# Adding the routed experts' results to their tokens' rows by accumulating indirect transfers instead of a store and gathers

**Trace summary.** How to read it: one execution, slowest core, us unless ns; L and a number is a source line. 1 busy time by engine, 2 the same in 40 slices (tenths; PEclk the granted TensorE clock), 3 DMA queues, 4 the chain that set the end, 5 groups by cost and what they waited for, 6 DMA issues and landing times.

```text
span 1619.6 us, 23394 instructions; the slowest of 8 cores (1592.4 to 1619.6 us)
## 1 busy us (share of the span) xinstructions
PE 1143.0 (71%) x6467; PEld 538.6 (33%) x6591; DVE 748.2 (46%) x1659; ACT 528.9 (33%) x1241; POOL 292.5 (18%) x329
## 2 busy tenths in 40 slices
PE   0393988989863564555599999826999996278763
PEld 0141434444331122222244444413555553033221
DVE  4030766767674545445356531101333332047667
ACT  0120646555463142332311111202555552112112
POOL 2002111111000111111122020251222221043331
PEclk9995999999996776767799999967999999589897
DMA  9959997868504961322299635398777778979995
GB/s 148 142 82 136 135 113 133 136 115 122 105 2 115 182 183 53 113 76 85 104 148 164 114 73 104 66 162 210 236 231 237 227 219 154 229 235 322 319 309 211
DMA packets 140360, 253.08 MB, mean 156 GB/s; under 512 B 28288, under 2 KB 80256, under 8 KB 139216
## 3 DMA queue, kind: packets, MB, share of 16 engines
q0 software_dynamic: 70672, 141.30, 49.2%
q1 hardware_dynamic: 69568, 110.27, 21.6%
HBM read 259.12 MB, written 74.97 MB: 206 GB/s over the span
## 4 chain that ended last, share of the span: by engine, by line
PE 27%; DMA 14%; DVE 5%; issue 2%; POOL 1%; DVEq 1%; SPq 0%; ACT 0%; POOLq 0%; ACTq 0%
PE ps L1293 10%; PE ps L1263 6%; PE ps L1269 6%; DMA cg<-ys_sp,slotu 5%; DMA ys_sp<-yb 5%; DMA xr<-y1b_sp,tok 3%; DVE y1r L1640 3%; PE tr L1302 2%; POOL cg L1189 1%; DMA hs_sp<-hst 1%; PE ps L1365 1%; PE tr L1324 0%; DVE yb L1627 0%; PE ps_lg L1253 0%; DVE tef L1590 0%
## 5 line engine op out<-in xcount | busy, mean ns | idle before, releaser
L424 ACT ACTIVATE p_b<-ps_sc,mn_sb 128x256 bf16<-128x256 f32 x256 | 119.0, 470 | 157.6 <-DVE mn_sb L514 157.6
L270 PE MATMUL ps_pr<-xfm,qkvw 128*128 128x512 bf16 x498 | 121.1, 391 | 69.3 <-DMA xfm<-xown 67.3
L1365 PE MATMUL ps<-sdw,hsr 128*128 128x512 bf16 x501 | 126.9, 414 | 46.6 <-DVE y1r L1635 44.6
L1293 PE MATMUL ps<-wxs,xT 128*128 x610 | 154.1, 393 | 2.9 <-ACT xT L1383 1.1
L1613 DVE TENSOR_TENSOR h<-sg,ps 128x256 bf16<-128x256 bf16 x79 | 33.3, 421 | 221.8 <-ACT sg L1389 221.8
L1263 PE MATMUL ps<-y1fm,gu 128*128 128x512 bf16 x501 | 122.3, 385 | 2.6 <-PEq L1050 2.1
L514 DVE TENSOR_REDUCE mn_sb<-ps_sc 128x2 f32<-128x512 f32 x128 | 87.7, 686 | 74.2 <-PE ps_sc L317 72.4
L1269 PE MATMUL ps<-y1fm,gu 128*128 128x512 bf16 x500 | 120.1, 379 | 0.6
L1293 PE MATMUL ps<-wxs,hT 128*128 x305 | 83.3, 389 | 46.0 <-DVE yb L1627 44.7
L1156 POOL DMA_INDIRECT xr<-y1b_sp,tok x79 | 75.2, 952 | 216.5 <-PE tr L1302 205.2
L1640 DVE SCALAR_TENSOR_TENSOR y1r<-cg,wk,y1r 128x1024 f32<-128x1024 f32 x64 | 82.2, 1284 | 48.9 <-DMA cg<-ys_sp,slotu 43.8
(11 more groups left out here) (214 smaller groups left out, 1789.1 us busy)
## 6 DMA issues: line engine op xcount, KB each, us to landing
ys_sp<-yb SPq DMA_DIRECT2D x79, 512.0 KB, 3.5
ring<-x_all POOLq DMA_DIRECT2D x64, 512.0 KB, 7.7
wxs<-wx_in POOLq DMA_DIRECT2D x12, 768.0 KB, 32.8
wxs<-wx_in POOLq DMA_DIRECT2D x36, 256.0 KB, 15.0
xres<-x_own SPq DMA_DIRECT2D x16, 512.0 KB, 4.5
y_sp<-y1f SPq DMA_DIRECT2D x16, 512.0 KB, 2.7
hs_sp<-hst SPq DMA_DIRECT2D x8, 1024.0 KB, 11.2
hsr<-hs_sp SPq DMA_DIRECT2D x16, 512.0 KB, 15.8
```

Source lines behind the costliest of these rows:

```text
L270: i = e.matmul(out, lhs(kk), rhs(kk), start=(kk == 0), stop=(kk == 7))
L424: a = e.activation(out=p_b[:, G % 2, hh * 256:(hh + 1) * 256], in_=ps_sc[G % 2][:, hh * 256:(hh + 1) * 256], func=AF.Exp, bias=mn_sb[:, G ...
L1293: m = e.matmul(out, x, wxs[at // 512][:, bass.DynSlice(off, 512)], start=start, stop=stop)
L1365: m = e.matmul(psd[T % 2][nh][:], hsr[:, T % 4, c, :], sdw[:, c, nh * 512:(nh + 1) * 512], start=(c == 0), stop=(c == 15))
```

**Timings so far.**

| | before |
|---|---|
| time, median of 3 runs | 1624.46 us (1614.61 to 1650.87) |
| profiled execution, its own time | 1621.09 us |
| span of its slowest core | 1619.6 us |
| TensorE matmuls busy | 1143.0 us (71%) |
| VectorE busy | 748.2 us (46%) |
| ScalarE busy | 528.9 us (33%) |
| GpSimd busy | 292.5 us (18%) |
| share of the 16 DMA engines, software queue (GpSimd's) | 49.2% |
| share of the 16 DMA engines, hardware queue | 21.6% |

**Reference program.**

```python
shared_out = silu(xf @ shared_gate_w.T) * (xf @ shared_up_w.T) @ shared_down_w.T
topk_idx, w, _ = _route(xf, router_w, correction_bias)        # 4 of 16 experts for each token
combine = zeros((S, E)).at[arange(S)[:, None], topk_idx].add(w)
g = einsum('sc,ech->esh', xf, gate_w)
u = einsum('sc,ech->esh', xf, up_w)
h = silu(g) * u
hw = h * combine.T[:, :, None]
routed = einsum('esh,ehc->sc', hw, down_w)
...
x = layernorm(x + ffn(x))                                     # x is y1, [16384, 1024]
```

**Modification.** The store of each tile's results and the four gathers for each block of tokens go. Instead, GpSimd issues for each tile one indirect transfer that adds the row buffer's 128 rows to their tokens' rows in DRAM: even tiles into y1_sp (which holds y1 in float32), odd tiles into a second array y2_sp that starts as zeros. A tile's addition waits for the one two tiles back, into the same array, and the row buffer is written again when its own addition has landed. GpSimd issues the addition of tile i - 6 behind the gather of tile i. Each choice's weight is carried through the inversion as three bf16 parts and multiplied into the gated product, before the down product; empty slots point to 128 spare rows at the end of each array. The last stage loads one tile of y1_sp and one of y2_sp, six blocks deep in place of four, and makes one addition in place of four weighted ones. The zeros are stored during the attention's second part, and the y1 and y2 rows are read only when all additions have landed.

```diff
-          ("corr_in", [128, 16]), ("rc_in", [128, 496]), ("lo_in", [128, 256])]
-
-SCRATCH = [("local_sp", [128, 8, 2048], BF16), ("y1_sp", [16, 128, 1024], F32),
+          ("corr_in", [128, 16]), ("rc_in", [128, 496]), ("lo_in", [128, 256]), ("zero_in", [128, 1024])]
+
+SCRATCH = [("local_sp", [128, 8, 2048], BF16), ("y1_sp", [2176, 1024], F32),
            ("hs_sp", [16, 128, 16, 128], BF16),
-           ("y1b_sp", [2048, 1024], BF16), ("ys_sp", [NT * 128, 1024], F32)]
+           ("y1b_sp", [2176, 1024], BF16), ("y2_sp", [2176, 1024], F32)]
...
+        e.dma_start(out=d["y1b_sp"][2048:2176, :], in_=d["zero_in"]).then_inc(k.s_zerob, 16)
...
+        e.dma_start(out=d["y1_sp"][2048:2176, :], in_=d["zero_in"]).then_inc(k.s_zero, 16)
+        e.dma_start(out=d["y2_sp"][2048:2176, :], in_=d["zero_in"]).then_inc(k.s_zero, 16)
         for T in range(16):
+            e.dma_start(out=d["y2_sp"][T * 128:(T + 1) * 128, :], in_=d["zero_in"]).then_inc(k.s_zero, 16)
...
+        def scatter(j):
+            e.wait_ge(yea, j + 1)
+            e.wait_ge(yed, j + 1)
+            if j >= 2:
+                e.wait_ge(s_add[j % 2], 16 * (j // 2))
+            e.indirect_dma_start(out=d[("y1_sp", "y2_sp")[j % 2]],
+                                 out_offset=bass.IndirectOffsetOnAxis(ap=tok[:, j:j + 1], axis=0),
+                                 in_=yb[:, j % 2, :], in_offset=None, compute_op=OP.add
+                                 ).then_inc(s_add[j % 2], 16)
...
             gather(i)
+            if i >= 6:
+                scatter(i - 6)
         e.wait_ge(dn_mm, 66)
         for g in range(4):
+            scatter(NT - 6 + g)
             e.dma_start(out=sdw[:, 4 * g:4 * g + 4].rearrange("p a b -> p (a b)"),
                         in_=d["sdw_in"][:, 4096 * g:4096 * g + 4096]).then_inc(s_sdw, 16)
-        e.wait_ge(dn_mm, NT)
-        e.wait_ge(s_ys[0], 16 * 40)
-        e.wait_ge(s_ys[1], 16 * 39)
-        for T in range(16):
-            if T >= 3:
-                e.wait_ge(cgf, T - 2)
-            for kk in range(4):
-                e.indirect_dma_start(out=cg[T % 3][:, kk, :], out_offset=None, in_=d["ys_sp"],
-                                     in_offset=bass.IndirectOffsetOnAxis(
-                                         ap=t["slotu"][:, kk, T:T + 1], axis=0)
-                                     ).then_inc(s_cg[T % 3], 16)
+        for j in range(NT - 2, NT):
+            scatter(j)
...
-        def store_y(i):
-            e.wait_ge(yea, i + 1)
-            e.wait_ge(yed, i + 1)
-            e.dma_start(out=d["ys_sp"][i * 128:(i + 1) * 128, :], in_=yb[:, i % 2, :]
-                        ).then_inc(s_ys[i % 2], 16)
-
         def load_hidden(T):
-            e.dma_start(out=hsr[:, T % 4], in_=d["hs_sp"][T]).then_inc(s_hsr[T % 4], 16)
+            e.dma_start(out=hsr[:, T % NB], in_=d["hs_sp"][T]).then_inc(s_hsr[T % NB], 16)
 
         def load_y1(T):
-            e.dma_start(out=y1r[:, T % 4, :], in_=d["y1_sp"][T]).then_inc(s_y1r[T % 4], 16)
-
-        for i in range(NT):
-            if i >= 3:
-                store_y(i - 3)
-            if i == 74:
-                e.wait_ge(dn_mm, 69)
-                for T in range(4):
-                    load_hidden(T)
-                    load_y1(T)
-        for i in range(NT - 3, NT):
-            store_y(i)
+            e.dma_start(out=y1r[:, T % NB, :], in_=d["y1_sp"][T * 128:(T + 1) * 128, :]
+                        ).then_inc(s_y1r[T % NB], 16)
+
+        def load_y2(T):
+            e.dma_start(out=y2r[:, T % NB, :], in_=d["y2_sp"][T * 128:(T + 1) * 128, :]
+                        ).then_inc(s_y2r[T % NB], 16)
+
+        e.wait_ge(dn_mm, 69)
+        for T in range(NB):
+            load_hidden(T)
+        e.wait_ge(dn_mm, NT)
+        e.wait_ge(s_add[0], 16 * 40)
+        e.wait_ge(s_add[1], 16 * 39)
+        for T in range(NB):
+            load_y1(T)
+            load_y2(T)
         for T in range(16):
-            if T + 4 < 16:
+            if T + NB < 16:
                 e.wait_ge(sd_mm, T + 1)
-                load_hidden(T + 4)
+                load_hidden(T + NB)
+                e.wait_ge(y2f, T + 1)
+                load_y2(T + NB)
             e.wait_ge(od, T + 1)
-            e.dma_start(out=d["out"][T * 128:(T + 1) * 128, :], in_=y1r[:, T % 4, :]
-                        ).then_inc(s_o[T % 4], 16)
-            if 1 <= T and T + 3 < 16:
-                e.wait_ge(s_o[(T - 1) % 4], 16 * ((T - 1) // 4 + 1))
-                load_y1(T + 3)
-        for s in s_o:
-            e.wait_ge(s, 16 * 4)
+            e.dma_start(out=d["out"][T * 128:(T + 1) * 128, :], in_=y1r[:, T % NB, :]
+                        ).then_inc(s_o[T % NB], 16)
+            if 1 <= T and T - 1 + NB < 16:
+                e.wait_ge(s_o[(T - 1) % NB], 16 * ((T - 1) // NB + 1))
+                load_y1(T - 1 + NB)
+        for b in range(NB):
+            e.wait_ge(s_o[b], 16 * ((16 - b + NB - 1) // NB))
...
-                m = e.matmul(k.ps_lg[:, 0:2 * NT], ohp[:, T % 2, kk, :],
+                m = e.matmul(k.ps_lg[:, 0:5 * NT], ohp[:, T % 2, kk, :],
...
-                    e.wait_ge(s_ys[j % 2], 16 * (j // 2))
+                    e.wait_ge(s_add[j % 2], 16 * (j // 2))
                 e.copy(out=yb[:, j % 2, 0:512], in_=ps[2][:]).then_inc(yea, 1)
...
+            e.tensor_copy(out=wp[:, 0], in_=wk[:])
+            e.drain()
+            e.tensor_tensor(out=wr[:], in0=wk[:], in1=wp[:, 0], op=OP.subtract)
+            e.drain()
+            e.tensor_copy(out=wp[:, 1], in_=wr[:])
+            e.drain()
+            e.tensor_tensor(out=wr[:], in0=wr[:], in1=wp[:, 1], op=OP.subtract)
+            e.drain()
+            e.tensor_copy(out=wp[:, 2], in_=wr[:])
...
-            e.tensor_scalar(out=o[:, :, 1, :], in0=o[:, :, 0, :], scalar1=float(T), scalar2=None,
+            e.tensor_scalar(out=o[:, :, 1, :], in0=o[:, :, 0, :], scalar1=float(T + 1), scalar2=None,
                             op0=OP.mult, op1=OP.bypass)
+            for q in range(3):
+                e.tensor_tensor(out=o[:, :, 2 + q, :], in0=o[:, :, 0, :],
+                                in1=wp[:, q, :, T:T + 1].broadcast_to([128, 4, NT]), op=OP.mult)
...
+            hi = k.ps_lg[:, NT:2 * NT]
+            e.tensor_scalar(out=tm[:, 0:1], in0=rc[:, 367:368], scalar1=2176.0, scalar2=None, op0=OP.add,
+                            op1=OP.bypass)
             e.tensor_copy(out=tef[:], in_=k.ps_lg[:, 0:NT])
-            e.drain()
-            e.scalar_tensor_tensor(out=tef[:], in0=k.ps_lg[:, NT:2 * NT], scalar=128.0, in1=tef[:],
-                                   op0=OP.mult, op1=OP.add)
+            e.tensor_copy(out=wsl[:], in_=k.ps_lg[:, 2 * NT:3 * NT])
+            e.drain()
+            e.scalar_tensor_tensor(out=tef[:], in0=hi, scalar=128.0, in1=tef[:], op0=OP.mult, op1=OP.add)
+            e.tensor_scalar(out=tok[:].bitcast(F32), in0=hi, scalar1=0.0, scalar2=tm[:, 0:1], op0=OP.is_equal,
+                            op1=OP.mult)
+            e.tensor_tensor(out=wsl[:], in0=wsl[:], in1=k.ps_lg[:, 3 * NT:4 * NT], op=OP.add)
+            e.drain()
+            e.scalar_tensor_tensor(out=tef[:], in0=tok[:].bitcast(F32), scalar=-128.0, in1=tef[:], op0=OP.add,
+                                   op1=OP.add)
+            e.tensor_tensor(out=wsl[:], in0=wsl[:], in1=k.ps_lg[:, 4 * NT:5 * NT], op=OP.add)
             e.drain()
             e.tensor_copy(out=tok[:], in_=tef[:]).then_inc(tok_ok, 1)
...
-                e.tensor_tensor(out=h2[:, i % 2, :], in0=sg2[:, i % 2, :], in1=ps[i % 2][:, 256:512],
-                                op=OP.mult).then_inc(hm, 1)
+                e.scalar_tensor_tensor(out=h2[:, i % 2, :], in0=ps[i % 2][:, 256:512],
+                                       scalar=wsl[:, i:i + 1], in1=sg2[:, i % 2, :], op0=OP.mult,
+                                       op1=OP.mult).then_inc(hm, 1)
...
                 e.tensor_copy(out=yb[:, j % 2, 512:1024], in_=ps[3][:]).then_inc(yed, 1)
 
         for T in range(16):
-            y = y1r[:, T % 4, :]
-            e.wait_ge(s_y1r[T % 4], 16 * (T // 4 + 1))
+            y = y1r[:, T % NB, :]
+            e.wait_ge(s_y1r[T % NB], 16 * (T // NB + 1))
             e.wait_ge(sd_mm, T + 1)
             for nh in range(2):
-                h = y1r[:, T % 4, nh * 512:(nh + 1) * 512]
+                h = y1r[:, T % NB, nh * 512:(nh + 1) * 512]
                 m = e.tensor_tensor(out=h, in0=psd[T % 2][nh][:], in1=h, op=OP.add)
             m.then_inc(y2a, 1)
             e.drain()
-            e.wait_ge(s_cg[T % 3], 64 * (T // 3 + 1))
-            for p in range(4):
-                m = e.scalar_tensor_tensor(out=y, in0=cg[T % 3][:, p, :], scalar=t["wk"][:, p, T:T + 1],
-                                           in1=y, op0=OP.mult, op1=OP.add)
-                if p == 3:
-                    m.then_inc(cgf, 1)
-                e.drain()
+            e.wait_ge(s_y2r[T % NB], 16 * (T // NB + 1))
```

(32 more changed lines are left out.)

**Forecast.** Additions' transfer time and row-buffer wait were taken to bound the expert loop, the shared down product the last stage: 1624 - 48 + 7 + 100 = about 1683 us, range 1580 to 1810.

**After the run.** New time over old: 1.0163, so slower.

The changed kernel takes 1642.83 us, median of 4 runs (1639.85 to 1645.9); the kernel before took 1616.6 us beside it, mean of 3 runs (1610.6 to 1624.46). The ratio is 1.0163, 95% interval 1.0099 to 1.0226: slower, by about 26 us. Whether it is slower by more than 2% is left open by the interval. Runs in which one die was disturbed are left out of all comparisons here.

What follows compares the result with a forecast made beforehand.

Steps and rivals of the forecast that it cites:

- The loop: Expert loop, 79 tiles: gather plus addition take 4.9 us per tile against 3.6, so about 100 us more.
- two passes: Expert loop: an accumulating transfer also reads its destination, estimated as two passes of an indirect transfer, 3.4 us of sixteen engines.
- the 1.7 us: Price of one indirect 512 KB transfer in sixteen engines' time, 107.5/64, used for each pass of a loop addition.
- the pace before: Expert loop before the change: 200/55 = 3.6 us per tile, set by TensorE with a transfer side nearly as full.
- The wait: Expert loop: row buffer held until its addition lands, 7 to 8 us; over two buffers 4.5 to 5 us per tile.
- The last stage: After the loop: one load and addition per tile; shared down product bounds it, 126.9 us plus about 20; about 48 saved.
- The hidden stage: Widened inversion adds 237 columns to 64 products, costing about 7 us.
- The zero stores into the second array: Zero stores run where transfers have room; no cost was entered in the sum.
- The strongest way to the other side: Loop: destination read pipelined, addition costs a gather, 3.2 us under 3.6; kernel about 1583 us; chance of faster 0.20.

**Why the prediction was wrong: right in direction, its cost of the loop mis-sized.**

**The main cause.** The kernel is slower because adding to rows in DRAM occupies the transfer engines about 2 us per tile longer than a plain write of the same rows (4.3 us of sixteen engines against 2.3, the tile's gather included), and the expert loop, at 3.4 us per tile before, has no room for that. With the adding taken out of the transfer, a packet of the queue took 0.16 us on average instead of 0.31, and the kernel took 1574 us. With the plain store put back in the loop and all else left, it took 1546 us, against 1643 for the changed kernel and about 1612 for the one before in the same session (1617 beside the changed kernel). So additions in place of stores cost 92 us (mean of the cores) to 97 us (slowest core, from two sessions), and what the change gains elsewhere, about 65 us net of its own small costs, does not cover it. Without the adding, cores 0 to 3 ended 97 us earlier on average (1619.0 to 1522.0) and cores 4 to 7 71 us earlier (1636.5 to 1565.3); what held these four back in that run was not found.

**The loop: forecast +100 us, measured +60.** The prediction priced an addition as two passes over a plain row transfer, 3.4 us of sixteen engines, added 1.5 us for the gather, took 4.9 us per tile against 3.6, and multiplied the difference by all 79 tiles. This is the step that failed, in three places. First, two passes were right but a pass was priced too high: the 1.7 us came from gathers of the last stage, whose 4 KB packets took 0.21 us on average, while in the loop a plain packet typically took 0.16 us and one that adds 0.33, which makes 2.6 us for an addition. With three row buffers in place of two, evictions no longer waited for additions, the engines were 99.9% occupied, and a tile took 4.14 us (4.54 with two). Second, the pace before was 3.41 us in the middle of the loop; 3.6 came from a window that held a stall near its beginning. The dear addition and the slow pace before partly cancel: the difference was 1.13 us per tile where 1.3 was charged, some 10 us over 58 tiles. Third, and largest, some 30 us: the difference applies only to these 58 tiles of the middle (+65.3 us). The first 8 tiles lost 4.8 us, since they were slow before as well (53.3 us), and the last 12 tiles gained 9.7 us where 12 x 1.3 = 16 us were charged. At the loop's end the kernel before stood still, on core 0 63 us in eight evictions, while 8 MB for the last stage came in; the change moves the y1 blocks out of this place. With the store in the loop again, these 12 tiles took 69.0 us in place of 86.5, a gain of the change that the prediction did not count.

**The wait: partly right.** The prediction also derived 4.5 to 5 us per tile from the row buffer's round: eviction, issue, landing, over two buffers. The measured round is that: an addition lands 7.4 us after its issue, forecast 7 to 8, and two tiles take 9.1 us on average. But it is the smaller limit: a third buffer brought 0.4 us per tile, while landing grew from 7.4 to 10.4 us and TensorE began to wait for the gathers behind the additions in the queue.

The Trainium skill ("Collectives: The Full Stack", the section on the bandwidth ceiling) states that the reduce step of a collective reads two sources for each write, so that ReduceScatter runs at about half the rate of AllGather's copy, and that the add itself is not what costs. The packets agree in size: typically 0.33 us with adding against 0.16 without. Whether the read or the arithmetic takes the time was not separated here, and the profile's byte counts do not hold the read: they are the same with and without adding (243.92 MB read and 84.67 MB written on every core).

**The last stage: forecast -48 us, measured -56.** Four row gathers and four weighted additions per block became one load and one addition: VectorE's additions fell from 82.2 to 19.6 us, and the shared down product (121.2 us busy) bounds the stage, as forecast. The measured -56 holds a loss of about 4 us from the lower granted clock of cores 4 to 7; on cores 0 to 3 the stage took 130.8 us, -60. With stores in place of the additions it took 122.0 us. The trace shows where the rest goes: TensorE waits 13.9 us at the beginning for the product's weights, which GpSimd issues between the last additions. That is the cost of their place in the queue and not of the adding: with the transfers kept and the adding taken out the stage took 130.1 us, with the same wait (12.4 us on core 0).

**The hidden stage (shared gate and up product): forecast +7 us, measured +10.2.** The forecast charged the wider products of the inversion. With these products narrowed back to 158 columns the stage took 232.7 us, which is 5.7 us less, and 4 us less than in the three other runs with the wide products (236.4 to 236.9). So the width costs a little less than forecast. The 4.5 us that stay fit VectorE's added steps, which the prediction left out; this was only argued.

**The zero stores into the second array: forecast nothing, perhaps 7 us.** The first hidden tile came at 815.7 us in place of 808.4 (means of eight cores), at 816.5 to 820.7 us in three more runs with 18 blocks of zeros, and at 827.8 us where 35 were stored. The cores of one run differ by 14 to 25 us at this place, so this is a hint and not shown.

**The strongest way to the other side**, an addition at the cost of a gather and a time of 1583 us, is near what the row-wise transfer does when it does not add: 1574 us. The adding is what decides it. The direction was called rightly, and for the reason that the runs show, though with 1.0 to 2.3% the runs leave open whether the change is slower by more than 2%. That the loop's pace came out near the forecast, 4.54 us per tile against 4.9, is in part luck: the engines alone allowed 4.14, and the wait for the row buffer made up half of the difference.

**What to carry to other kernels.**

An accumulating transfer is not a store with a sum for free: price it by the engines' time per tile beside all other traffic of that stage, and ask whether the engines, not only the compute engine, have that room. When a stage is near its transfer limit, another buffer mostly turns one wait into the next: it brought back 0.4 of the 1.1 us per tile here. When a per-tile cost is multiplied by a count of tiles, take out the tiles that are already held by something else; the loop's two ends were worth some 30 us here (21 tiles charged 1.3 us each, while together they gained 4.9 us).

**What the runs showed of the hardware.**

- An indirect transfer that writes 128 rows of 4 KB to scattered places occupied the engines no longer than a store to one place: with the gather 2.2 to 2.3 us of sixteen engines per tile, 2.2 to 2.4 us with the store in the same loop, 4.3 to 4.4 us with adding (packets of 4 KB, tiles 24 to 66, all cores). In time it was not the same everywhere: tiles 8 to 66 took 187 us on cores 0 to 3 and 226 us on cores 4 to 7, 197 us with the store and 263 us with adding.
- A packet of 4 KB typically took 0.33 us when it added to DRAM and 0.16 us when it wrote.
- GpSimd's instruction for an adding transfer took 1.59 us, for a plain one 0.98 us:

```profile
L1176 POOL DMA_INDIRECT y_sp<-yb,tok x79: 964/980/1003, 1092.3 to 1391.4; - x79
```

- The engines' share was at 96 to 99.9% while they moved 174 to 183 GB/s by the profile's count, against 245 GB/s at 71% without adding. That count is the same for a run with and without adding, so what an addition reads of its destination is not in it; a low rate by this count does not show that the engines have room.
